# Value products of a head streamed over their own 17 columns instead of 128

**Trace summary.** The page is one execution under the profiler, slowest core; times in us unless marked ns, Lnnn a source line. Parts: engine busy times, 40 slices in busy tenths (PEclk is TensorE's granted clock), DMA queues, the critical chain, the costliest instruction groups (busy, mean ns, idle before and its releaser), DMA issues. The chain is left out here.

```text
span 1477.9 us, 38087 instructions
## 1 busy us (share of the span) xinstructions
PE 1328.1 (90%) x12162; PEld 1125.1 (76%) x12162; DVE 1202.1 (81%) x1999; ACT 1006.6 (68%) x2105; POOL 327.3 (22%) x1045
## 2 busy tenths in 40 slices
PE   6954799999999899999999899999999899999996
PEld 4643588777887788777887788777887788777775
DVE  1122788998889888998889888998889888999994
ACT  1144477777777677777777677777777777776664
POOL 1003111242114211241114211241114211241111
PEclk9977799999999999999999999999999999999998
DMA  2000000010001100010001100010001100010000
GB/s 77 30 0 33 24 12 16 18 50 27 12 18 48 31 12 15 18 50 29 10 17 49 30 14 13 18 50 28 11 18 48 31 15 13 18 50 28 17 18 11
DMA packets 36802, 37.87 MB, mean 26 GB/s; under 512 B 5048, under 2 KB 36472, under 8 KB 36600
## 3 DMA queue, kind: packets, MB, share of 16 engines
q1 hardware_dynamic: 36600, 35.31, 7.7%
HBM read 22.80 MB, written 12.49 MB: 24 GB/s over the span
## 5 line engine op out<-in xcount | busy, mean ns | idle before, releaser
L554 PE MATMUL pair<-v_aug,wT 128*128 (+1 forms) x4608 | 589.7, 278 | 0.9 <-ACT o_raw L848 0.4
L554 PEld LDWEIGHTS pair<-v_aug,wT 128*128 128x128 f32 x4608 | 553.5, 193 | 19.5 <-ACT qf L809 1.5
L554 PE MATMUL pair<-stack 98*128 98x128 bf16 (+1 forms) x3072 | 478.5, 246 | 97.0 <-ACT wT L841 50.9
L554 PEld LDWEIGHTS pair<-stack 98*128 98x128 bf16 (+1 forms) x3072 | 285.6, 98 | 220.4 <-issue 151.0
L962 DVE MAX8 top_a<-pair 128x8 f32<-128x746 f32 x384 | 356.6, 929 | 67.6 <-PE pair L554 54.0
L980 DVE MAX8 top_b<-rest 128x8 f32<-128x746 f32 x384 | 358.9, 935 | 25.3 <-issue 1.6
L973 DVE MATCH_REPLACE8 rest<-top_a,pair 128x746 f32<-128x746 f32 x384 | 355.3, 925 | 0.3 <-issue 0.3
L832 ACT ACTIVATE pen<-pair,top_b 128x746 bf16<-128x746 f32 x384 | 338.9, 883 | 19.8 <-DVE top_b L980 9.9
L841 ACT ACTIVATE wT<-pair 128x768 f32<-128x768 f32 x384 | 309.7, 807 | 1.0 <-PE pair L554 1.0
L554 PE MATMUL pair<-neg_big,pen 128*128 128x128 bf16 x2304 | 309.6, 220 | 0.0
L823 ACT ACTIVATE stack<-pair 2x128 bf16<-2x128 f32 x384 | 103.3, 269 | 286.4 <-PE pair L554 267.9
(11 more groups left out here) (110 smaller groups left out, 1045.9 us busy)
## 6 DMA issues: line engine op xcount, KB each, us to landing
qk_parts<-parts SPq DMA_DIRECT2D x48, 192.0 KB, 1.9
stack<-qk_parts SPq DMA_DIRECT2D x128, 72.0 KB
stack<-qk_parts SPq DMA_DIRECT2D x128, 48.0 KB
stack<-qk_parts SPq DMA_DIRECT2D x128, 24.0 KB
x_sb<-in_x_dram SPq DMA_DIRECT2D x8, 375.0 KB
out_dram<-res SPq DMA_DIRECT2D x8, 320.0 KB
out_dram<-res SPq DMA_DIRECT2D x8, 53.0 KB
W_rows<-in_L_tok_W_dram SPq DMA_DIRECT2D x1, 320.0 KB, 3.0
```

What stands on the lines that cost most here:

```text
L554: return nc.tensor.matmul(o, lhsT=l, rhs=r, start=start, stop=stop, skip_group_check=True)
```

**Starting point.**

| | before |
|---|---|
| median of 3 runs | 1482.22 us (1480.51 to 1482.32) |
| span of the profiled execution | 1477.9 us |
| TensorE, matmul | 1328.1 us (90%), 12162 |
| TensorE, weight load | 1125.1 us (76%) |
| VectorE | 1202.1 us (81%) |
| ScalarE | 1006.6 us (68%) |
| GpSimd | 327.3 us (22%) |
| mean granted TensorE clock | 0.975 |

**Computes.**

```python
qkv = x @ qkv_w.T + qkv_b
q, k, v = jnp.split(qkv, [c, 2 * c], axis=-1)      # c = 128, split in 8 heads of 16
logits = jnp.einsum('bmd,bpd->bmp', qd * scale, kd)
_, idx = lax.top_k(logits, TOPK)                    # TOPK = 16
k_sel = gather(k, idx)
v_sel = gather(v, idx)
attn = jax.nn.softmax(jnp.einsum('bmd,bmkd->bmk', q * scale, k_sel), axis=-1)
out = jnp.einsum('bmk,bmkd->bmd', attn, v_sel)
...
return out @ wo_w.T + wo_b
```

**Change tried.** The moving operand of the value products starts at the head's first column and has its 17 columns; the region of the PSUM bank they write is 17 wide, and ScalarE reads it from the bank's column 384 on.

```diff
-        def values_from(h):
-
-            return max(0, DA * (h + 1) - P)
-
...
-            obank = pair[3][:, 1, 3 * P:4 * P]
+            obank = pair[3][:, 1, 3 * P:3 * P + DA]
...
-                    first = values_from((i // NT) % HEADS)
+                    first = DA * ((i // NT) % HEADS)
                     for k in range(NT):
                         last = mm(obank, wT[:, s, k // 3, P * (k % 3):P * (k % 3 + 1)], 
                                   v_aug[:, b + i // TPB, k, :, :].rearrange("p h d -> p (h d)")[:, first:first + P],
                                   k == 0, k == NT - 1)
...
-                    at = 3 * P + DA * h - values_from(h)
+                    at = 3 * P
                     act.wait_ge(s_pv, n + 1)
                     nc.scalar.activation(o_raw[:, b + i // TPB, i % NT, DA * h:DA * (h + 1)],
                                          pair[3][:, 1, at:at + DA], ACT.Copy).then_inc(s_o, 1)
```

More of the change, by code:

```diff
@@ L720, in period @@
                         copied(pe, number)
-                    first = values_from((i // NT) % HEADS)
+                    first = DA * ((i // NT) % HEADS)
                     for k in range(NT):
                         last = mm(obank, wT[:, s, k // 3, P * (k % 3):P * (k % 3 + 1)],
-                                  v_aug[:, b + i // TPB, k, :, :].rearrange("p h d -> p (h d)")[:, first:first + P],
+                                  v_aug[:, b + i // TPB, k, :, :].rearrange("p h d -> p (h d)")[:, first:first + DA],
                                   k == 0, k == NT - 1)
```

**After the run.** New time over old: 1.147, so slower.

The changed kernel took 1701.11 us (median of 4 runs, 1687.67 to 1703.87) against 1481.37 us before: a ratio of 1.147, 95% interval 1.143 to 1.152. It is slower by 220 us.

A forecast was written before the change was run, and what follows sets the result against it. TensorE was taken to bound periods with front work, VectorE those without. About 6 us from shorter record spacing and perhaps 2 us from the last record ending earlier summed to 8 us, giving 1474 us, range 1430 to 1498.

The forecast's parts named there:

- forecast of 1474 us: Whole kernel: 8 us saved, all from TensorE time; faster 0.50, within 0.2% 0.27, slower 0.23.
- strongest rival: TensorE clock: thin streams count as idleness, one step in ten at half clock, about 1550 us; slower in all 0.23.
- the weight loads set the pace of the value products: Value products: a float32 load occupies about 110 ns, as long as the 0.111 us spacing, so most of 1.3 us stays.
- the gain at full clock: Value products: 2 ns per record, 9 us over 384 steps, about 6 kept; last record some 90 ns earlier, perhaps 2 us.
- what bounds each stretch of the kernel before: Steady stretch: TensorE, 189.30 of 200.00 us busy; near the end without front work: VectorE, 2.81 of 3.00 us.

**Why the prediction was wrong.**

**Where the time went.** The main cause is TensorE's clock. With 17 columns the mean granted clock was 0.777 instead of 0.975, and the kernel took 1701 us instead of 1481. The clock has two levels here, 2.4 and 1.2 GHz, so a mean of 0.777 means (1 - 0.777)/0.5 = 45% of 1702.1 us, about 759 us, at 1.2 GHz, against 5% of 1477.9 us, 74 us, before. In the closing stretch, which has no front work, a period takes 4.49 us at half clock and 2.98 us before, so a microsecond at half clock does 2.98/4.49 = 0.66 of the work: (759 - 74) x 0.34 gives some 230 us, near the 220 measured. This conversion takes the closing stretch's ratio for all others and is a rough estimate.

**Why the clock fell.** In these runs it went with how many columns the value products stream, and not with TensorE's busy share. With 128 columns the kernel took 1481 us (clock 0.975), with 96 it took 1479 (0.975), with 64 it took 1488 (0.963) and with 17 it took 1701 (0.777). From 600 us to near the end the clock was 0.99 with 128 and with 64 columns, so in the steady part the fall comes between 64 and 17. In all four the weight loads of the value products at full clock kept the same 1.42 us per step, so the engine's schedule hardly differed. With sixteen 128-column products added to each step of the 17-column kernel the clock was 0.974 and the time 1685 us, less than without the added work; with four 17-column products added instead it was 0.688 and the time 2307 us. The busy share points the other way: the 17-column kernel's TensorE was busy for 180.00 of 180 us in the closing stretch, at clock 0.50, while that of the kernel before was busy for 2.70 of 3.00 us there, at 1.00. The Trainium skill, page "TensorE: Matmul & The Clock Gate", section "What's actually happening", says that the clock gate goes by how busy TensorE has been; these runs disagree where "busy" is read as the occupancy of the profile, and agree if it is read as streaming. How the chip itself counts is not shown by them.

**The step that failed: the clock was left out of the sum.** The forecast of 1474 us added up only TensorE time saved, and took the clock as unchanged without a reason, although the value products were about to stream 17 columns instead of 128. Its strongest rival had the right mechanism, thin streams counting as idleness, but had it wrong twice. In weight: any slower outcome got a chance of 0.23. In size: it let one step in ten run at half clock, each for 2.1 us more, which gave 1550 us; the runs show 45% of the span at half clock, and 1.5 us more for a period of the closing stretch (4.49 for 2.98). The stated range ended at 1498 us, so even its own rival lay outside it.

**Right: the weight loads set the pace of the value products.** The prediction estimated from a 98-column bf16 load (125 ns) and a float32 load (193 ns) that one float32 load occupies about 110 ns, as long as the spacing between two records, and so foresaw that narrow products would hardly start faster. At full clock the twelve loads took 1.42 us before and after, (1.42 - 0.192)/11 = 0.112 us from one to the next. That the loads hold this spacing with 17 columns is shown; the two passes of 128 columns that the estimate assumed for float32 are not shown by themselves, so how close it came may be in part luck. The Trainium skill, same page, section "Weight-path perf modes — Fast Weight Load (FWL) and DoubleRow", says that loads of 128 weights are sped up unless they are float32; this trace agrees: 98 ns for 128 bf16 columns, 125 for 98, 193 for 128 of float32.

**Slightly off: the gain at full clock.** The prediction counted 2 ns saved per record, 6 us in all, and 2 us for the last record ending sooner. The spacing did not change measurably. The last record did end sooner: twelve records span 1.41 us instead of 1.50, and the estimate had been 90 ns. With 96 columns, where the clock held, twelve records took 1.53 us in the closing stretch for 1.55 before, and the whole gain was 0.19% (0.07 to 0.31%), about 3 us. What 17 columns would gain if the clock held no run shows.

**Right: what bounds each stretch of the kernel before.** At its end, without front work, the kernel before ran at VectorE's period of 2.98 us, so TensorE time saved there was worth nothing. The danger lay in that same stretch: the value products' weight loads take 1.42 us of each period, with few columns left to stream beside them, and there the clock fell to half and stayed. VectorE's idle time ahead of its first maximum grew from 67.6 to 270.5 us over the whole kernel.

**What to carry to other kernels.**

Before narrowing the moving operand of a product whose weights are reloaded each time, look at what sets its spacing: where the weight loads do, the columns beyond those needed cost next to nothing, and taking them out saves next to nothing. They may even be what holds the clock: compare the granted clock by stretch before and after, above all where that product is most of TensorE's work, and trust it over the busy share. If columns are to be cut, cut some and measure: here 96 columns were about 3 us faster than 128, 64 were 8 us slower and 17 were 220 us slower.

**What the runs showed of the hardware that was not expected.**

- TensorE can be busy without a gap for 180 us at half clock: 1093 matmuls, granted clock 0.50. With the value products at 17 columns it did not come back in that stretch, though each period also held bf16 products of 128 and 373 columns.
- Added work can make a kernel faster: sixteen more 128-column bf16 products per step of the 17-column kernel shortened the closing period from 4.49 to 3.28 us, and the whole from 1701 to 1685 us (one run).
- Weight loads slow down with the clock as streams do: twelve float32 loads took 1.42 us at full and 2.68 us at half clock.
